# Eight recurrence chunks ahead of the experts, other places for the weight pieces and the scatters, the tail on VectorE

**Profiler page.** The page is one execution under the profiler, slowest core; times in us unless marked ns, Lnnn a source line. Parts: engine busy times, 40 slices in busy tenths (PEclk is TensorE's granted clock), DMA queues, the critical chain, the costliest instruction groups (busy, mean ns, idle before and its releaser), DMA issues.

```text
span 560.3 us, 12875 instructions
## 1 busy us (share of the span) xinstructions
PE 455.7 (81%) x3798; PEld 358.9 (64%) x3799; DVE 319.2 (57%) x599; ACT 217.1 (39%) x354; POOL 271.0 (48%) x546
## 2 busy tenths in 40 slices
PE   1864367947977989999999999999999887889622
PEld 1751134524545977988888888888888776656311
DVE  4890698947844544454454454454454533338976
ACT  4860325535565423333333233233333322215550
POOL 4627157877863243434434434434434443334784
PEclk9996599869978999999999999999999988999766
DMA  8703052986544123431212212212212111018744
GB/s 260 267 2 106 29 178 77 317 297 224 164 146 125 53 82 102 141 101 59 66 52 70 66 50 72 64 48 75 57 56 74 41 45 34 20 40 311 289 150 150
DMA packets 40825, 63.85 MB, mean 114 GB/s; under 512 B 4701, under 2 KB 29536, under 8 KB 40800
## 3 DMA queue, kind: packets, MB, share of 16 engines
q1 hardware_dynamic: 32512, 45.41, 25.6%
q0 software_dynamic: 6480, 16.92, 8.5%
q10 hardware_dynamic: 1808, 1.19, 0.7%
HBM read 40.00 MB, written 24.42 MB: 115 GB/s over the span
## 4 chain that ended last, share of the span: by engine, by line
issue 36%; POOL 22%; DMA 17%; PE 11%; DVE 9%; POOLq 2%; ACT 1%; another core or an unknown queue 1%; DVEq 0%; SPq 0%; ACTq 0%
DMA y_dram<-rows_raw 14%; POOL slots_dram L430 7%; PE bankC L1017 3%; PE bankB L1017 3%; PE bankA L1017 2%; POOL y_dram L476 2%; POOL stat L394 2%; DMA w_raw<-x_in 2%; DVE w_raw L910 1%; POOL rows_raw L467 1%; POOL rows_raw L463 1%; POOL spare L459 1%; POOL rows_raw L455 1%; POOL rows_raw L460 1%; POOL spare L474 1%
## 5 line engine op out<-in xcount | busy, mean ns | idle before, releaser
L1017 PE MATMUL bankA<-rows_raw,w_raw 128*128 128x256 f16 (+1 forms) x936 | 104.2, 266 | 4.0 <-DVE rows_raw L924 2.7
L1017 PE MATMUL bankC<-w_raw,rows_raw 128*128 x852 | 101.7, 276 | 4.6 <-issue 3.7
L1017 PE MATMUL bankB<-rows_raw,w_raw 128*128 128x256 f16 (+1 forms) x936 | 103.9, 265 | 0.0
L1017 PEld LDWEIGHTS bankA<-rows_raw,w_raw 128*128 x936 | 86.6, 98 | 16.9 <-issue 5.8
L1017 PEld LDWEIGHTS bankC<-w_raw,rows_raw 128*128 128x128 f16 x852 | 82.3, 99 | 19.6 <-issue 8.8
L1017 PEld LDWEIGHTS bankB<-rows_raw,w_raw 128*128 x936 | 87.3, 98 | 10.4
L430 POOL DMA_INDIRECT slots_dram<-rows_raw,pos_i x64 | 75.1, 1174 | 30.5 <-issue 20.4
L476 POOL DMA_INDIRECT y_dram<-rows_raw x71 | 72.5, 1021 | 30.5 <-issue 30.5
L934 DVE TENSOR_TENSOR rows_raw<-rows_raw 128x512 f16<-128x512 f32 (+1 forms) x78 | 50.2, 644 | 52.4 <-ACT rows_raw L653 52.4
L930 DVE SCALAR_TENSOR_TENSOR rows_raw<-rows_raw,bankA 128x512 f32<-128x512 f32 (+1 forms) x39 | 24.9, 640 | 88.9 <-ACT rows_raw L648 88.9
L648 ACT ACTIVATE rows_raw<-bankA 128x512 f32<-128x512 f32 (+1 forms) x39 | 21.8, 559 | 126.6 <-PE bankA L1017 99.9
(11 more groups left out here) (175 smaller groups left out, 686.4 us busy)
## 6 DMA issues: line engine op xcount, KB each, us to landing
work<-w_exp_in SPq DMA_DIRECT2D x24, 512.0 KB
rows_raw<-slots_dram SPq DMA_DIRECT2D x32, 260.0 KB
w_raw<-y_dram SPq DMA_DIRECT2D x8, 1024.0 KB, 13.2
w_raw<-x_in SPq DMA_DIRECT2D x9, 512.0 KB, 4.3
out<-w_raw SPq DMA_DIRECT2D x8, 512.0 KB, 2.9
work<-x_in SPq DMA_DIRECT2D x7, 512.0 KB
slots_dram<-fill SPq DMA_DIRECT2D x9, 260.0 KB
y_dram<-rows_raw POOLq DMA_INDIRECT x71
```

Source lines behind the costliest of these rows:

```text
L1017: last = pe.matmul(out_ap, lhsT, rhs, start=(n == 0), stop=(n == len(todo) - 1))
```

**Timings so far.**

| what | value |
|---|---|
| median of 3 runs | 559.93 us (558.07 to 560.33) |
| the profiled execution's own time | 562.1 us |
| its span on the chip | 560.3 us |
| PE, DVE, ACT, POOL busy | 455.7, 319.2, 217.1, 271.0 us |
| window 40 to 60 us: PE, DVE, ACT, POOL busy | 8.27, 2.13, 0.00, 13.88 us |
| window 140 to 160 us: PE, DVE, ACT, POOL busy, clock | 15.27, 12.49, 10.55, 15.84 us, 0.84 |
| window 180 to 200 us: PE busy, clock | 19.82 us, 1.00 |
| window 500 to 520 us: PE, DVE busy, clock, DMA | 19.97, 14.50 us, 1.00, 278 GB/s |
| window 520 to 540 us: PE, DVE, POOL busy, clock, DMA | 8.68, 16.61, 16.71 us, 0.71, 208 GB/s |
| window 540 to 560 us: PE, DVE busy, DMA | 4.65, 16.08 us, 171 GB/s |

**Computes.**

```python
def _L0_attn_ref(x, Wq, Wv, Wg, Wo, beta, ln_g, ln_b):      # x is xn
    q, v = x @ Wq, x @ Wv
    # per sequence: states[t] = sigmoid(beta) * states[t-1] + v[t]
    y = (q * states).reshape(B, S, D)
    y = (y - mu) * jax.lax.rsqrt(var + LN_EPS) * ln_g + ln_b
    return (y * jax.nn.silu(x @ Wg)) @ Wo

def _L0_ffn_ref(layer_input, router_weight, w_in, w_out, bias):
    logits = (x @ router_weight.T).astype(jnp.float32)
    top_vals, top_idx = jax.lax.top_k(logits, TOP_K)          # 2 of 8
    top_gates = jax.nn.softmax(top_vals, axis=1)
    # for every expert: acc += gate * (silu(a) * b @ wo.T), a, b = split(x @ wi.T)
    return acc.reshape(B, L, D) + bias

xn = _layernorm(x, axis=-1)
s = _L0_attn_ref(xn, ...)
g = _silu(_L0_ffn_ref(xn, ...))
x = x + s * g
```

**Change tried.**

- All eight chunks run ahead of the experts. What is left of the last one (transposing z, the affine part, the gate and the output product) goes between the parts of the first two blocks.
- ScalarE still makes the high parts of the weights in chunks 0 to 5. VectorE makes the low parts of a chunk's four pieces one chunk later (1 to 6), between the scan and the product with q, ahead of that chunk's statistics instead of behind its own.
- The burst of 14 scatters becomes nine in five portions (1, 2, 2, 2, 2), each portion behind another step of the routing. After that eight follow each chunk's statistics instead of eleven.
- After the blocks there is only the end: sums, products and the sum with x are all on VectorE, none on GpSimd, and SiLU follows chunk by chunk.
- The x rows for the end are loaded once the eighth output product is done.

```diff
-EARLY = CH - 2
+W_CHUNKS = CH - 2
 PIECES = 4
-PIECE = E * EW // (EARLY * PIECES)
+PIECE = E * EW // (W_CHUNKS * PIECES)
 STAGES = 4
 X_EARLY = 7
 AHEAD = 4
-X_POOL = 6
-SUMS_POOL = (1, 2, 3, 4)
 GROUPS = 2
 GT = NT // GROUPS
 GC = CH // GROUPS
@@ -71,8 +69,8 @@
 ROWS_OUT = TOPK * T
 NO_ROW = float(ROWS_OUT + 1)
 N_SCATTERS = TOPK * NT
-SCATTERS_FIRST = 14
-SCATTERS_EACH = 11
+SCATTERS_FIRST = 9
+SCATTERS_EACH = 8
...
-                        sp.wait_ge(w_lo_ready, EARLY * PIECES)
-                        sp.wait_ge(p_lo_ready, KD * (EARLY - 1))
+                        sp.wait_ge(w_lo_ready, W_CHUNKS * PIECES)
+                        sp.wait_ge(o_ps, CH)
...
-                if c < X_POOL:
-                    sp.wait_ge(pool_added, c + 1)
-                else:
-                    sp.wait_ge(dve_added, c + 1 - X_POOL)
+                sp.wait_ge(dve_added, c + 1)
                 sp.dma_start(out_v[:, c * TPC:(c + 1) * TPC, :], res[c]).then_inc(stored, 16)
...
             done = SCATTERS_FIRST
-            scatter(0, done)
-            for c in range(EARLY):
+            scatter(0, 1)
+            pool.wait_ge(logits_done, CH)
+            scatter(1, 3)
+            pool.wait_ge(chosen_ready, GROUPS)
+            scatter(3, 5)
+            pool.wait_ge(states_ready, 1)
+            scatter(5, 7)
+            pool.wait_ge(routed, GROUPS)
+            scatter(7, done)
+            for c in range(CH):
                 if c >= 1:
                     pool.wait_ge(z_ready, c)
                 rstd(0, y_var, c + 1, y_rstd)
...
-            pool.wait_ge(x_early_loaded, 16 * X_EARLY)
-            def add_x(c):
-                pool.wait_ge(gated, c + 1)
-                pool.tensor_tensor(res[c], res[c], x_of(c), ALU.add).then_inc(pool_added, 1)
-            def sum_y(c):
-                pool.wait_ge(y_loaded[c], 16)
-                pool.tensor_tensor(res[c], y_in[c][:, :, 0, :], y_in[c][:, :, 1, :], ALU.add)\
-                    .then_inc(pool_sum, 1)
-            for c in range(EARLY, CH):
-                pool.wait_ge(z_ready, c)
-                rstd(0, y_var, c + 1, y_rstd)
-                if c == EARLY:
-                    for early in SUMS_POOL:
-                        sum_y(early)
-            for c in range(X_POOL):
-                add_x(c)
...
+            repeat(act, 1, W_CHUNKS, 1, recur)
+            recur(CH - 2, convert=False)
+            recur(CH - 1, convert=False, last=True)
             act.dma_start(half_bias, bias).then_inc(bias_loaded, 16)
-            halves(0, 0, 0)
+            half(0, 0, 0, 0)
+            affine(CH)
+            half(0, 0, 1, 0)
+            split_p(CH)
+            high_slots(1, 1, True)
             act.wait_ge(bias_loaded, 16)
             act.activation(half_bias, half_bias, ACT.Copy, scale=0.5).then_inc(bias_halved, 1)
-            halves(1, 1, 1)
+            half(1, 1, 0, 1)
+            keep_s(CH)
+            high_slots(2, 0, False)
+            half(1, 1, 1, 1)
...
-            recur(EARLY, False, (0,), late_buffers)
-            recur(CH - 1, False, SUMS_POOL, late_buffers)
-            affine(CH, late_buffers)
-            split_p(CH, late_buffers)
-            silu_moe(*range(len(SUMS_POOL) + 1, CH))
+            for c in range(CH):
+                act.wait_ge(moe_sum, c + 1)
+                act.activation(res[c], res[c], ACT.Silu).then_inc(moe_silu, 1)
...
+                for i in range(PIECES if convert else 0):
+                    dve.wait_ge(w_hi_ready, (c - 1) * PIECES + (i + 1))
+                    piece = bass.ds(((c - 1) * PIECES + i) * PIECE, PIECE)
+                    dve.scalar_tensor_tensor(w_lo[:, piece], wst[:, i % STAGES, :], WSCALE, w_hi[:, piece],
+                                             ALU.mult, ALU.subtract).then_inc(w_lo_ready, 1)
                 dve.wait_ge(q_ps, c + 1)
                 dve.wait_ge(states_ready, c + 1)
                 dve.scalar_tensor_tensor(states, bankB[:, :, :], 1.0 / WSCALE ** 2, states,
                                          ALU.mult, ALU.mult).then_inc(prod_ready, 1)
                 if later:
-                    times_gate(c, buffers)
+                    times_gate(c)
+                    low_p(c)
...
-                for i in range(PIECES if convert else 0):
-                    dve.wait_ge(w_hi_ready, c * PIECES + (i + 1))
-                    piece = bass.ds((c * PIECES + i) * PIECE, PIECE)
-                    dve.scalar_tensor_tensor(w_lo[:, piece], wst[:, i % STAGES, :], WSCALE, w_hi[:, piece],
-                                             ALU.mult, ALU.subtract).then_inc(w_lo_ready, 1)
...
-            repeat(dve, 2, EARLY, 1, recur)
+            recur(0, False)
+            recur(1)
+            with dve.Fori(2, W_CHUNKS + 1, 1) as c:
+                recur(c)
+            recur(CH - 1, False)
...
 
             low_slots(0, 0)
-            halves(0, 0)
+            half(0, 0, 0)
+            times_gate(CH)
+            half(0, 0, 1)
+            low_p(CH)
+            low_slots(1, 1)
...
-            recur(EARLY, False, late_buffers)
             sum_y(0)
-            finish(0)
-            recur(CH - 1, False, late_buffers)
-            for c in range(1, 4):
+            for c in range(CH):
+                if c + 1 < CH:
+                    sum_y(c + 1)
                 finish(c)
-            sum_y(5)
-            sum_y(6)
-            times_gate(CH, late_buffers)
-            finish(4)
-            sum_y(7)
-            for c in range(5, CH):
-                finish(c)
-            for c in range(X_POOL, CH):
-                add_x(c)
+                if c >= 1:
+                    add_x(c - 1)
+            add_x(CH - 1)
...
-            repeat(pe, 1, EARLY - 1, 1, recur)
-            recur(EARLY - 1, last=True)
+            repeat(pe, 1, CH - 1, 1, recur)
+            recur(CH - 1, last=True)
...
+            def first_blocks():
+                transpose_slots(0, 0, True)
+                pe.wait_ge(w_lo_ready, W_CHUNKS * PIECES)
+                off = weights_at(0)
+                pe.wait_ge(slot_lo_ready, 1)
+                hidden(0, 0, 0, off, True)
+                transpose_z(CH)
+                hidden(0, 0, 1, off, True)
+                pe.wait_ge(w_ready, KD * CH)
+                transpose_slots(1, 1, True)
+                off = weights_at(1)
+                pe.wait_ge(slot_lo_ready, 2)
+                hidden(1, 1, 0, off, False)
+                project_out(CH)
+                transpose_slots(2, 0, False)
+                hidden(1, 1, 1, off, False)
+                outputs(0, 0, weights_at(0), True)
+            first_blocks()
...
-            pe.wait_ge(g_ready, 2 * BLOCKS)
-            pe.wait_ge(y_sb, BLOCKS)
-            project(bankA, 1, EARLY).then_inc(v_ps, 1)
-            for c in range(EARLY, CH):
-                recur(c, c == EARLY, late_buffers, c == CH - 1)
-            transpose_z(CH)
-            project_out(CH, late_buffers)
```

More of the change, by code:

```diff
@@ L172, in build @@
         x_late = part(w_raw, (CH - X_EARLY) * TPC * D).rearrange("p (t d) -> p t d", d=D)
-        late_buffers = recurrence_buffers(w_raw)
         assert at[0] <= E * EW
@@ L275, in build @@
         y_loaded = [sem(f"y_loaded{c}") for c in range(CH)]
-        pool_sum, moe_sum, moe_silu, gated, pool_added, dve_added = map(
-            sem, ("pool_sum", "moe_sum", "moe_silu", "gated", "pool_added", "dve_added"))
+        moe_sum, moe_silu, gated, dve_added = map(
+            sem, ("moe_sum", "moe_silu", "gated", "dve_added"))
         stored = sem("stored")
@@ L316, in _ @@
                              no_tokens).then_inc(pads_filled, 16)
-            with sp.Fori(3, EARLY) as c:
+            with sp.Fori(3, W_CHUNKS) as c:
                 load_w(c)
@@ L493, in _ @@
             scatter_y(BLOCKS - 1, (BLOCKS - 1) % 2)
-            n[0] += 3 * BLOCKS
-            pool.wait_ge(x_early_loaded, 16 * X_EARLY)
-            def add_x(c):
-                pool.wait_ge(gated, c + 1)
-                pool.tensor_tensor(res[c], res[c], x_of(c), ALU.add).then_inc(pool_added, 1)
-            def sum_y(c):
-                pool.wait_ge(y_loaded[c], 16)
-                pool.tensor_tensor(res[c], y_in[c][:, :, 0, :], y_in[c][:, :, 1, :], ALU.add)\
-                    .then_inc(pool_sum, 1)
-            for c in range(EARLY, CH):
-                pool.wait_ge(z_ready, c)
-                rstd(0, y_var, c + 1, y_rstd)
-                if c == EARLY:
-                    for early in SUMS_POOL:
-                        sum_y(early)
-            for c in range(X_POOL):
-                add_x(c)
         @block.scalar
@@ L596, in keep_s, with recur @@
                                scale=1.0 / WSCALE).then_inc(s_ready, 1)
[L598 to L606, removed]
+            def recur(c, convert=True, last=False):
                 later = not isinstance(c, int) or c >= 1
                 if later:
-                    affine(c, buffers)
-                    split_p(c, buffers)
+                    affine(c)
```

(84 more changed lines are left out.)

**Effect.** The edit saved 2.0% of the run time.

The changed kernel takes 548.32 us (median of 10 runs, 546.14 to 552.69) against 560.45 us for the kernel before (10 runs, 554.73 to 563.81): ratio 0.9796, 95% interval 0.9757 to 0.9834, 12.1 us faster. The profiled execution after took 544.76 us, with a span of 543.0 us. What the stages show in one execution each is good for where the time went, not for how much of it to a few us.

The account below looks back on a forecast made before the run. Prediction: bounds are VectorE's routing stall after GpSimd's burst, GpSimd's pace in the chunks, and a 61 us end. Terms -12 +16 +5 -17 sum to -8, about 552 us, range 540 to 564.

Parts of the forecast that it names:

- the routing: Routing: splitting the burst of 14 scatters over the routing's steps nearly removes VectorE's idle time before choosing, -12 us.
- the chunks: Chunks ahead of the experts: eight scatters each give 14.5 us per chunk; seven gaps 109 us against five's 93, +16 us.
- the first expert blocks: First expert blocks: the last chunk's rest, about 3.6 us of TensorE work and some waiting, falls between them, +5 us.
- the end: End: y loads start at 505.04 us, 24 VectorE passes and 12.6 MB take 38 to 40 us, -17 us.
- the routing's stall: Before VectorE's choosing: a 13.3 us stall, taken to come from GpSimd's burst of 14 scatters, however it holds VectorE up.
- the second gap: Between chunk statistics, where the list of blocks is made: claimed to stay longer, near 22 us.
- The rival that was named: Routing: the stall isn't the burst's doing and stays, taking back 12 us: 564 us; no own chance, slower had 0.18.

**Why the prediction came out right, and where its terms were off.**

The forecast was 552 us, faster, by -12 us in the routing, +16 in the chunks, +5 in the first expert blocks and -17 at the end. The kernel takes 548.3 us, 12.1 less than before where 8 less was forecast. The direction is as forecast, and the routing's stall has the cause that was named. In the two traces the four stages changed by -17.3, +13.0, +5.1 and -18.1 us; these add up to more than the medians' difference, because both profiled executions lie off their medians. Judged by the medians of four kernels, the forecast number is closer than its parts: spreading the burst is worth 8.0 to 8.2 us, not 12, and everything else, forecast as a loss of 4 us (+16 +5 -17), is a gain of 4.2 to 4.4. The two errors went opposite ways, so part of the closeness is luck.

**The routing.** The step was: VectorE's idle time before the choosing is the doing of the burst of 14 scatters and vanishes once it is split. That is so. With nine scatters in five portions in place of the burst, and nothing else changed, VectorE's idle time in the old kernel fell from 17.84 us to 1.19, and the kernel from 560.7 to 552.5 us. With the burst of 14 put back into the new kernel it went from 548.3 to 556.3 us. At the start of the choosing the size was set too low, 12 us for 16.7. The sum took as given that TensorE finishes the last logits (the routing products) at 46.3 us. But TensorE was held up by the same burst; without it, it is done at 42.9. A row of the disturbed trace was used as the undisturbed floor. In the total the same term was set too high. In the old layout the trace shows where the rest goes: the first block starts 13 to 14 us after the last of GpSimd's 64 scatters, and that one came only 7.7 us earlier (155.44 us instead of 163.12). In the new layout the traces don't show it: with the burst of 14 put back, their spans differ by 14.3 us, where the medians differ by 8.0.

**The chunks.** The step was: with eight scatters instead of eleven a chunk takes 14.5 us, and the second gap, where the list of blocks is made, stays near 22. Five gaps are within about 1 us of the forecast (14.6, 14.5, 15.5, 14.0, 15.0 us), the last is 12.2 and the second 17.2. So the term that was mis-sized is mainly the second gap, by 5 us; seven gaps took 103.1 us, not 109, which is 10.2 more than the five of before and not 16. The way from the last statistics to the first block, which the sum left out, grew by 2.8 us, and both make the stage's 13.0. With the burst of 14 left in the new kernel the stage grew by 10.8 us, so it is mostly in this term that the forecast loss of everything else turned into a gain. Two more chunks are cheap here because GpSimd's row of scatters had set the pace: five gaps of 18.6 us became seven of 14.7. Then it is no longer GpSimd alone: ahead of the third statistics it waits 3.06 us for VectorE, which is busy for 16.0 of that gap's 17.2 us. In the old layout the reverse can be seen: moving five scatters into its fifth chunk made that gap 18.4 us instead of 14.8.

**The first expert blocks.** The rest of the last chunk between them was put at 5 us and cost 5.1 (327.8 us for the blocks instead of 322.7; 328.0 in the new kernel with the burst of 14 put back, 320.3 in the old one with the burst split).

**The end.** The step was: with the loads of y starting at 505 us, VectorE's 24 passes and 12.6 MB of transfers need 38 to 40 us, which makes this stage 44 us instead of 61. From the first load of y they needed 39.0 us (504.02 to 543.0), and the stage 42.8. The step left out what GpSimd had cost. That VectorE alone is faster than VectorE with GpSimd isn't plain, since it has six sums more to do. With these six sums given back to GpSimd, the kernel took 554.6 us instead of 548.3 and this stage 48.6 instead of 42.8: beside a GpSimd sum of 3.27 us a product on VectorE took 3.37 us instead of 1.22. The kernel before had the same in its last chunks' gate products, 3.81 us for a pair at 519 us where a pair took 1.36 at 507. That accounts for 5.8 of the 18.1 us saved; how the rest divides between the two chunks that moved away, the sums over the experts taken off GpSimd and the order of the passes, no run separates.

**The main cause of the measured gain** is therefore that GpSimd's burst of 14 scatters no longer runs beside TensorE's routing products: 8.0 to 8.2 us of the 12.1, by both ways of trying it. The other 4.2 to 4.4 us are the rest of the change, where 18.1 us saved at the end more than pay for the two chunks and their remainder ahead of and between the blocks. The two parts add up within their uncertainty. Of the 17 us gained at the choosing, about half reach the median.

**The rival that was named**, that the stall isn't the burst's doing and the time ends at 564 us, had no share in it. With nine scatters in one burst the choosing started at 53.1 us, as the ninth scatter's end would have it.

**What stays open** is the way in which the burst holds TensorE and VectorE up. It isn't a property of every stretch beside a burst: with eight scatters in a burst right behind the last logits, VectorE chose, counted and scanned from 43 us on undisturbed, and the kernel took 551.3 us. It isn't a border in VectorE's program: with 64 empty instructions ahead, the choosing still began at 60.7 us. Nor is it TensorE's clock: with the burst of 14 in the new kernel the products came in groups from 42.9 us on, while the granted clock was still 1.00 up to 44 us. It fell to 0.50 after that, TensorE having been busy for 0.83 us of the last 2. What is common to the four kernels with the stall is a burst beside TensorE's 8-column products, which then come a few at a time, and a VectorE that starts only 1.5 to 2.4 us after GpSimd's last scatter ends, which is 0.2 to 1.5 us after the scatters' last packets. The delay of the products themselves is the smaller part where it can be read: in the kernel before TensorE has finished them at 46.3 us, 3.4 us late, and has gone on to its next products, 13.3 us ahead of VectorE's start. Whether the signal comes late or VectorE acts on it late wasn't separated.

**What to carry to other kernels.**

An engine that stands idle for longer than its inputs explain, and starts right when another engine's burst ends, should be tested by moving the burst; here a single wait ahead of the second scatter removes the idle time as well as five portions do. When an engine with its own fixed amount of work sets the pace of a stage, other work can be moved into that stage at a fraction of its price, while more of the fixed work moved into it is paid for: five scatters, 3.6 us in the gap that took them. And before two engines share a stretch of elementwise work on the same memory, look at how long each takes beside the other: a pass on a second engine that blocks the first can be worse than none.

**What the runs showed of the hardware that was not expected.**

- In this kernel a run of indirect scatters from GpSimd, one every 1.28 us, beside TensorE's routing products (128x8) slows these from 96 in 2.54 us to mostly four to six every 0.73 us, and VectorE, which waits for them, starts after the burst: at 59.62 and 60.06 us with 14 scatters, 53.12 with nine, 42.91 with one. A burst of eight beside VectorE's choosing, which ran from 43.0 to 46.9 us, did not hold it up.
- GpSimd's and VectorE's two-input passes over 128x1024 fp32 values in SBUF exclude each other for whole instructions: 3.37 us for a VectorE product that began 0.98 us after a GpSimd sum of 3.27 us, against 1.22 alone; the sum took 2.33 us where VectorE wasn't in its way. The Trainium skill, page "SBUF — State Buffer", section "Who interferes with whom", says that a VectorE instruction with two SBUF inputs contends with a GpSimd instruction that reads SBUF, and that contention on the ports the two share is an exclusive lock. The trace agrees: the product ended 1.08 us after the sum.
